# A transformer block with window attention on one core: the last head projected before its division, late loads spread over heads 6 to 10, more bias rows issued by GpSimd

## The edit

**Head 11.** Heads 8 to 10 alone go through `rd`, `spread` and `normalise` into `on1` (48 rows, a row of ones at partition 64, zeros elsewhere); their reciprocals no longer need head 11. SP issues the five output DMAs of head 10 as soon as it is copied, and head 11 has no output DMA: its copy in `osb`, undivided, is multiplied as it lies with `wl`, its 16 rows of the projection weight and a column that picks the denominator (`products_of_last`). The product has tokens on partitions, so DVE divides with one reciprocal of a column and a `scalar_tensor_tensor` per tile of 128 tokens, which adds the residual too. **Projection.** `projection_of_eight` and `projection_of_rest` add up in one PSUM bank, and one addition into `xres` serves both; the projection's bias is a row of `wp1` that meets the row of ones. Units 2 to 7 of the projection of heads 0 to 7 move from behind head 11's sums into `projection(c)`; `projection(3)` moves behind `hidden(0)`, and `shift_of_hidden` behind `projection(1)`. **Norm.** The inverse square root is a power on POOL, ACT normalises instead of POOL, and Gelu's table is loaded ahead. **Loads.** SP's late loads stand in the turns of heads 6 to 10, with x in four pieces; POOL zeroes padding at head 6, and SP waits for that at head 7. For heads 8 to 11 the high bias rows of part 1 are issued by POOL instead of SP. The SBUF places of the late tiles change so that they are free at those heads. **Others.** `reciprocal_parts(0)` and `(1)` move behind the last maxima of their head; the two high parts of the hidden weights move from ACT's head 11 to its heads 9 and 10.

SP:

```diff
-                else:
+                elif part == 0:
...
+            def load_residual(c):
+                sp.dma_start(xres[:, 4 * c:4 * c + 4], x_tiles[:, 4 * c:4 * c + 4]).then_inc(x_late_in[c], 16)
...
+                if h == A8 - 2:
...
+                        sp.wait_ge(op_in[n % RING], operands_loaded(n, 0))
+                        sp.wait_ge(rest_in[n % RING], operands_loaded(n, 1))
+                    for dst, src in ((w10[:], mlp_w1[0:P]), (w11[0:C - P], mlp_w1[P:C]), (w11[C - P:P], mlp_w1[P:C])):
+                        sp.dma_start(dst, src).then_inc(s["hidden_in"], 16)
+                if h == A8 - 1:
+                    sp.wait_ge(s["wp_zero"], 4)
+                    for dst, src in ((sel_in[:], selector), (wp0[:], proj_w[0:P]), (wp1[0:L1], proj_w[P:P + L1])):
+                        sp.dma_start(dst, src).then_inc(s["late_in"], 16)
+                if h == A8:
+                    for l in range(2):
+                        sp.dma_start(rb[:, l], rows[l:l + 1].to_broadcast([P, C])).then_inc(s["late_in"], 16)
+                    load_residual(0)
+                if h == A8 + 1:
+                    load_residual(1)
+                    load_residual(2)
+                if h == HEADS - 2:
+                    load_residual(3)
+                    for j in range(4):
+                        sp.dma_start(wl[32 * j:32 * j + KD, j, 0:C], proj_w[KD * LAST:C]).then_inc(s["wl_in"], 16)
+                    sp.wait_ge(s["rden_ready"], 2)
...
                     for k in range(2):
...
-            sp.wait_ge(s["osb_ready"], HEADS)
-            for n, (dst, src) in enumerate(output_rows(HEADS - 1)):
-                sp.dma_start(dst, src).then_inc(s["last_out_in"] if n else s["last_den_in"], 16)
+                    sp.dma_start(w2t[:], mlp_w2.rearrange("(m p) c -> p m c", p=P)).then_inc(s["w2_in"], 16)
+            sp.wait_ge(s["osb_ready"], LAST)
+            for n, (dst, src) in enumerate(output_rows(LAST - 1)):
+                sp.dma_start(dst, src).then_inc(s["ten_out_in"] if n else s["ten_den_in"], 16)
             sp.wait_ge(s["rden_ready"], 3)
```

POOL (GpSimd):

```diff
+                        for l in range(1 - part, 2):
+                            pool.dma_start(qop[h % RING].bitcast(F32)[R_BIAS + 2 * a_ + l:R_MASK:4, c0:c1],
+                                           bias4[r0:r0 + n * (WS - 1) + 1:n, l, c0:c1]
...
+            def zero_late_weights():
...
+                for n, part in enumerate((wl[:], wp1[32:64], wp1[64:P])):
+                    g.memset(part, 0.0).then_inc(s["wp_zero"], 1)
+                    pool.wait_ge(s["wp_zero"], n + 1)
+                g.tensor_copy(wl[:, :, C], ident[:, KD:P:32]).then_inc(s["wp_zero"], 1)
+                pool.wait_ge(s["wp_zero"], 4)
...
+                if h == A8 - 2:
+                    zero_late_weights()
...
+                if h == A8:
+                    pool.wait_ge(s["late_in"], N_LATE)
+                    g.tensor_tensor(wp1[C - P:C - P + 1], rb[C - P:C - P + 1, 0], vshift[C - P:C - P + 1], ALU.add
+                                    ).then_inc(s["rb_ready"], 1)
+                    pool.wait_ge(s["rb_ready"], 1)
...
+                pool.wait_ge(low_in[n % RING], low_biases_loaded(n, 0))
+                pool.wait_ge(low_rest_in[n % RING], low_biases_loaded(n, 1))
+            for n, (r0, r1, value) in enumerate(((32, 64, 0.0), (64, P, 0.0), (64, 65, 1.0))):
+                g.memset(on1[r0:r1], value).then_inc(s["p_zero"], 1)
+                pool.wait_ge(s["p_zero"], 3 + n)
             for c in range(NCH):
+                n = slice(4 * c, 4 * (c + 1))
+                pool.wait_ge(s["expo_ready"], 1)
+                pool.wait_ge(s["st2_var"], c + 1)
+                g.tensor_tensor(rstd[:, n], var[:, n], expo[:], ALU.pow).then_inc(s["st2_std"], 1)
+                pool.wait_ge(s["st2_std"], c + 1)
+                g.tensor_tensor(nmr[:, n], std[:, n], rstd[:, n], ALU.mult).then_inc(s["st2_rstd"], 1)
...
-            store_heads_output(HEADS - 2)
...
-                g.tensor_scalar(xn2[:, t], xres[:, t], rstd[:, t:t + 1], nmr[:, t:t + 1],
-                                ALU.mult, ALU.add).then_inc(s["xn2_ready"], 1)
```

ACT:

```diff
+            def last_output():
+
+                i = osb[:, LAST % 2].rearrange("p (i h w) -> p i h w", i=2, h=H)
+                act.wait_ge(o_in[LAST % 2], 5 * 16 * (LAST // 2))
+                act.wait_ge(s["pv_done"], 4 * LAST + 2)
+                a.copy(i[:, :, 0:WS, 0:WS], ps[:, 6, 0:2 * WIN].rearrange("p (i h w) -> p i h w", i=2, h=WS)
+                       ).then_inc(s["osb_ready"], 1)
+                act.wait_ge(s["pv_done"], 4 * LAST + 4)
+                r = ps[:, 7, 2 * WIN:QUAD].rearrange("p (i t) -> p i t", i=2)
+                a.copy(i[:, :, 0:WS, WS:W], r[:, :, 0:SIDE].rearrange("p i (h w) -> p i h w", h=WS))
+                a.copy(i[:, :, WS:H, :], r[:, :, SIDE:REST].rearrange("p i (h w) -> p i h w", w=W)
+                       ).then_inc(s["osb_ready"], 1)
...
-                    if h == HEADS - 1 and gi == 3:
-                        hidden_weights_high()
+                    if gi == 3 and h == LAST - 2:
+                        hidden_weights_high(w10h, w10, G2A)
+                    if gi == 3 and h == LAST - 1:
+                        hidden_weights_high(w11s, w11, G2B)
...
-                n = slice(4 * k, 4 * (k + 1))
-                act.wait_ge(s["st2_var"], k + 1)
-                a.activation(std[:, n], var[:, n], ACT.Sqrt).then_inc(s["st2_std"], 1)
...
+            last_output()
+            act.wait_ge(s["expo_ready"], 1)
+            a.activation(table[:], expo[:], ACT.Gelu)
+
+            def second_normalise(c):
+
+                act.wait_ge(s["st2_rstd"], c + 1)
+                for t in range(4 * c, 4 * c + 4):
+                    a.activation(xn2[:, t], xres[:, t], ACT.Identity, scale=rstd[:, t:t + 1],
+                                 bias=nmr[:, t:t + 1]).then_inc(s["xn2_ready"], 1)
...
+            second_normalise(0)
             second_channels(0)
-            second_std(2)
-            second_std(3)
+            second_normalise(1)
...
+                    if m == 4 and c + 2 < NCH:
+                        second_normalise(c + 2)
```

DVE:

```diff
-                if h in (HEADS - 3, HEADS - 2):
-                    k = h - HEADS + 3
-                    for par in range(2):
-                        dve.wait_ge(o_in[par], 5 * 16 * 2 * (k + 1))
-                    reciprocal_parts(k)
...
+                if h in (HEADS - 3, HEADS - 2):
+                    k = h - HEADS + 3
+                    for par in range(2):
+                        dve.wait_ge(o_in[par], 5 * 16 * 2 * (k + 1))
+                    reciprocal_parts(k)
...
-            def residual_of_eight(u):
...
+            for par in range(2):
+                dve.wait_ge(o_in[par], 5 * 16 * (LAST // 2))
+            dve.wait_ge(s["ten_den_in"], 16)
+            reciprocal_parts(2)
...
+                dve.wait_ge(x_late_in[c], 16)
                 for u in (2 * c, 2 * c + 1):
                     dve.wait_ge(s["pr_done"], u + 1)
...
-                    dve.wait_ge(s["res_ready"], u + 1)
-                    v_.tensor_tensor(xres[:, 2 * u:2 * u + 2], ps[:, 2 + u % 4, 0:2 * C].rearrange("p (k c) -> p k c", k=2),
-                                     xres[:, 2 * u:2 * u + 2], ALU.add).then_inc(s["x2_ready"], 1)
+                    v_.tensor_tensor(xres[:, 2 * u:2 * u + 2], ps[:, u % 2, 0:2 * C].rearrange("p (k c) -> p k c", k=2),
+                                     xres[:, 2 * u:2 * u + 2], ALU.add).then_inc(s["xa_ready"], 1)
+                for u in (2 * c, 2 * c + 1):
+                    dve.wait_ge(s["pl_done"], u + 1)
+                    products = ps[:, 4 + u % 2, 0:2 * (C + 1)].rearrange("p (k c) -> p k c", k=2)
+                    v_.reciprocal(r11[:, 2 * u:2 * u + 2], products[:, :, C]).then_inc(s["r11_ready"], 1)
+                for u in (2 * c, 2 * c + 1):
+                    dve.wait_ge(s["xa_ready"], u + 1)
+                    dve.wait_ge(s["r11_ready"], u + 1)
+                    products = ps[:, 4 + u % 2, 0:2 * (C + 1)].rearrange("p (k c) -> p k c", k=2)
+                    for k in range(2):
+                        t = 2 * u + k
+                        o = v_.scalar_tensor_tensor(xres[:, t], products[:, k, 0:C], r11[:, t:t + 1], xres[:, t],
+                                                    ALU.mult, ALU.add)
+                    o.then_inc(s["x2_ready"], 1)
...
+                v_.tensor_scalar(std[:, n], mv[:, n, 0], -1.0, None, ALU.mult)
                 v_.tensor_scalar(var[:, n], mv[:, n, 1], EPS, None, ALU.add).then_inc(s["st2_var"], 1)
-            def second_rstd(c):
...
+            dve.wait_ge(s["ten_out_in"], 4 * 16)
+            dve.wait_ge(s["p_zero"], 5)
             normalise(1, 0)
             normalise(1, 1)
             residual(0)
             normalise(1, 2)
-            second_rstd(0)
             residual(1)
+            dve.wait_ge(s["b1_done"], 1)
```

(84 more changed lines are left out.)

206 lines of the change are left out of this document (82 added, 124 removed).

## What the kernel has to compute

```python
h   = layer_norm(x, ln1_g, ln1_b)                    # padded with zeros to 28 x 28, cut into windows
q, k, v = split(win(h) @ qkv_w + qkv_b)              # 12 heads x 16
attn = softmax(q*scale @ k.T + bias_h + bias_w)      # relative position, from q
o   = attn @ v
x2  = x + (unwindow(o) @ proj_w + proj_b)
h2  = layer_norm(x2, ln2_g, ln2_b)
out = x2 + gelu(h2 @ mlp_w1 + mlp_b1) @ mlp_w2 + mlp_b2
```

## The kernel as it stood

| | |
|---|---|
| median of 3 runs | 299.33 us (298.6 to 302.65) |
| profiled execution | 298.07 us, of it 296.3 us span from first to last instruction |
| TensorE's mean granted clock | 0.925 of full speed |
| busy: PE / DVE / ACT / POOL | 259.4 / 164.6 / 128.5 / 92.7 us |

### One profiled run, no edit

The page is one execution under the profiler, slowest core; times in us unless marked ns, Lnnn a source line. Parts: engine busy times, 40 slices in busy tenths (PEclk is TensorE's granted clock), DMA queues, the critical chain, the costliest instruction groups (busy, mean ns, idle before and its releaser), DMA issues.

```text
span 296.3 us, 5322 instructions
## 1 busy us (share of the span) xinstructions
PE 259.4 (88%) x1980; PEld 201.0 (68%) x1980; DVE 164.6 (56%) x435; ACT 128.5 (43%) x233; POOL 92.7 (31%) x143
## 2 busy tenths in 40 slices
PE   0499979899969999999998995899788599999995
PEld 0445458897656777777775673468467478889995
DVE  4875476335686888887887782255499312011011
ACT  1244674433545776676665574352001653141300
POOL 7258480103000333324564412950057700000000
PEclk9999997999977999999998999569557999999999
DMA  6544003374712776777646648601000000101011
GB/s 183 158 120 115 5 2 81 75 173 117 164 39 67 167 175 164 189 183 189 165 134 165 154 82 244 184 19 31 0 0 1 0 2 0 53 2 53 0 55 53
DMA packets 22303, 27.90 MB, mean 94 GB/s; under 512 B 7147, under 2 KB 18515, under 8 KB 22277
## 3 DMA queue, kind: packets, MB, share of 16 engines
q1 hardware_dynamic: 19477, 24.90, 33.3%
q0 software_dynamic: 2272, 2.46, 3.5%
q10 hardware_dynamic: 528, 0.20, 0.3%
HBM read 5.81 MB, written 1.57 MB: 25 GB/s over the span
## 4 chain that ended last, share of the span: by engine, by line
PE 63%; DVE 11%; SPq 10%; DMA 6%; ACT 4%; issue 3%; ACTq 2%; DVEq 0%
PE ps L1289 11%; PE ps L1274 9%; PE ps L977 7%; PE ps L1012 6%; PE ps L1131 5%; PE ps L1067 4%; PE ps L1107 4%; DMA rd<-kst 3%; PE ps L1032 3%; SPq L345 2%; ACT pm L612 2%; DMA qop<-bias 2%; PE ps L1178 2%; DVE var L906 2%; SPq L382 2%
## 5 line engine op out<-in xcount | busy, mean ns | idle before, releaser
L799 DVE TENSOR_REDUCE nmax<-ps 98x2 f32<-98x392 f32 x96 | 52.9, 565 | 24.3 <-PE ps L1067 22.6
L612 ACT ACTIVATE pm<-ps 98x784 f32<-98x784 f32 x48 | 38.9, 825 | 22.7 <-PE ps L1107 22.7
L1067 PE MATMUL ps<-kop,qop 126*98 126x196 f32 x192 | 37.7, 282 | 3.4 <-DMA qop<-bias 1.7
L1067 PEld LDWEIGHTS ps<-kop,qop 126*98 126x98 f32 x192 | 26.3, 171 | 10.3 <-DVE nmax L799 4.1
L1289 PE MATMUL ps<-w2t,gl 128*128 128x192 f32 x192 | 31.7, 326 | 0.0
L1289 PEld LDWEIGHTS ps<-w2t,gl 128*128 128x128 f32 x192 | 31.4, 190 | 0.3
L1107 PE MATMUL ps<-qop,kop 128*98 128x196 f32 x192 | 28.2, 272 | 3.0 <-DMA qop<-shift 2.3
L675 ACT ACTIVATE gl<-ps,b 128x512 f32<-128x512 f32 x24 | 16.4, 688 | 26.5 <-PE ps L1274 26.1
L477 POOL DMA_DIRECT2D den<-osb x11 | 7.1, 643 | 63.1 <-ACT osb L625 63.1
L1107 PEld LDWEIGHTS ps<-qop,kop 128*98 128x98 f32 x192 | 23.1, 180 | 5.0 <-DMA qop<-shift 2.6
L1131 PE MATMUL ps<-pm,v_main 128*17 128x196 f32 x384 | 23.3, 365 | 3.1 <-ACT pm L612 3.0
(11 more groups left out here) (132 smaller groups left out, 458.8 us busy)
## 6 DMA issues: line engine op xcount, KB each, us to landing
qop<-bias SPq DMA_DIRECT2D x8, 343.0 KB
qop<-hl SPq DMA_DIRECT2D x12, 196.0 KB
kop<-hl SPq DMA_DIRECT2D x12, 196.0 KB
bias<-in_x SPq DMA_DIRECT2D x4, 384.0 KB, 4.6
xres<-in_x SPq DMA_DIRECT2D x2, 768.0 KB, 7.9
out<-xn SPq DMA_DIRECT2D x8, 192.0 KB, 2.0
kop<-kst SPq DMA_DIRECT2D x3, 477.8 KB
ot<-osb POOLq DMA_DIRECT2D x44, 32.0 KB, 2.2
```

What stands on the lines that cost most here:

```text
L612: a.activation(pm[0:HALF, gi], ps[0:HALF, b0:b0 + 2, 0:2 * WIN], ACT.Exp).then_inc(s["exp_done"], 1)
L799: v_.tensor_reduce(nmax[0:HALF, h % 2, 2 * n:2 * n + 2], ps[0:HALF, bank, 0:2 * WIN].rearrange("p (t k) -> p t k", t=2), AX.X, ALU.max, ne ...
L1067: o = mm(ps[0:HALF, bank, WIN * t:WIN * (t + 1)], q[0:R_MAX, WIN * n + HALF * t:WIN * n + HALF * (t + 1)], kk[0:R_MAX, WIN * n:WIN * (n + ...
```

## Measured

The edit saved 4.3% of the run time.

The changed kernel takes 285.69 us (median of 4 runs, 284.22 to 291.87) against 299.32 (298.6 to 302.65): a ratio of 0.9565, 95% interval 0.9496 to 0.9634. The profiled execution has a span of 284.0 us and took 285.82. The forecast was 284.0, in a range of 279 to 291. The total fits better than its terms do, which the profile shows one by one.

A forecast was written before the change was run, and what follows sets the result against it. It took the matmul chain from 233.69 us on as the bound, and before it waits and gaps that halve PE's clock. 192.7 + 18 + 69.7 + 0.5 = 280.9 us of span, plus 1.8 and 1.3, gave 284.0; range 279 to 291.

The forecast's parts named there:

- the 0.5 us for heads 6 to 10: ACT's high hidden weights moved from head 11 to heads 9 and 10: 0.5 us on the path, from 0 to 1.9.
- Part 1: Before spread(1, 0): reciprocals without head 11 remove the 8.8 us between the last sums and spread(1, 0).
- Part 2: Head 11 starts 3.4 us earlier without its shift-row gap; clock may stay up, spread(1, 0) at 192.7 instead of 208.81.
- (a): Rival: head 11 still runs at half clock, giving 287 us; chance 0.30.
- Part 3: From spread(1, 0) to hidden(0): 18 us after a gap, 17 without, from 18.3; DVE counted at 15.5, power and product 0.4.
- Part 4: From hidden(0) to the end: 69.7 us against 69.2, table and square-root wait gone, matmuls moved in.
- Rival (b): ACT's Identity not in Gelu's table set, so normalisations cost table loads: 5 us more, 289; chance 0.05.
- Part 5: Heads 6 to 10: SP's saved bias issues and its added load issues come to 0, bounds -2 and +4.
- rival (c): SP's inserted loads or their traffic hold heads 9 to 11, clock falls between: 4 to 8 us, 288 to 292; chance 0.12.

The follow-up runs named there:

- e6: e3 with rd of heads 8 to 10 fetched only after head 11's sums have been copied as well; 293.23 us.
- e3: Changed kernel with all late loads back at heads 9 and 10 behind all operands, hidden weights' high parts in head 11; 285.15 us, ratio 0.9467.
- e11: e3 with two x pieces and w2t issued after head 10's output DMAs, w10, w11 and wl after head 11's shift row landed; 283.01 us, ratio 0.9455.
- after again in group 3: The changed kernel unchanged, run once more as yardstick on the third group's chip; 289.37 us, ratio 0.9709.
- e2: Changed kernel with SP, not POOL, issuing part 1's high bias rows again; 289.19 us, ratio 0.9651.
- e12: e11 with POOL's memsets of on1 waiting for DVE's last partial maxima and selector copy; 285.41 us, ratio 0.9564.
- e9: Changed kernel with w10 and w11 loaded behind rd of heads 0 to 7, their high parts taken in head 11; 289.87 us, ratio 0.964.
- e1: Changed kernel with the w10 and w11 loads (768 KB) two heads later in SP's queue, head 8 instead of 6; 288.12 us, ratio 0.960.
- e5: Kernel before the change, with only part 1's high bias rows issued by POOL instead of SP; 297.33 us, ratio 0.9895.
- e4: Changed kernel with POOL's memsets of on1 waiting until DVE's small casts are done; 289.62 us, ratio 0.9677.

## Looking back

### Why the prediction was right, and where it wasn't

The time was right, 284.0 forecast and 285.69 measured, but part of that is luck: the span is 3.1 us off (280.9 forecast, 284.0 measured), and 1.3 us that the sum adds for the median over the profiled execution didn't come (here the median is 0.1 below it). Heads 6 to 10 cost 5 us more than forecast, and 1.9 of that came back behind them. The terms on the span, the 0.5 us for heads 6 to 10 put at the front:

| step | forecast | measured | off |
|---|---|---|---|
| `sums(10, 4)` starts (181.24 before) | 181.7 | 186.7 | +5.0 |
| to `spread(1, 0)` | 11.5 | 11.2 | -0.3 |
| to `hidden(0)` | 18 | 16.4 | -1.6 |
| to the end | 69.7 | 69.6 | -0.1 |

The signs that the prediction set itself are divided as well. No gap of over 1 us ahead of head 11's first weights, clock 1.00 in head 11 and no table load after Gelu's came true. Two that were to make it wrong came too: idle time before the scores of head 9 (3.70 us) and `hidden(0)` later than 214 us (214.36). `spread(1, 0)` is 10.9 us earlier, not 12 to 16.

- **Part 1 was right.** `rd` for heads 8 to 10 is just about the last thing that `spread(1, 0)` waits for (1.03 us), and it starts 2.8 us behind `sums(11, 4)`, where 10.6 us went by before. It was issued at 194.40 and used at 197.92, 3.5 us on, against my 4.1. e6 takes this edit back in e3 and gets the wait back.
- **Part 2 was right in kind.** Head 11's gap went and the clock stayed up, so (a) fell for this kernel. e3 and e11 show the mechanism: with the shift row behind four pieces of x come the gap and half clock, and 6 us of head 11 hang on it. I took POOL's memsets as hidden; they weren't quite, 0.72 us by the cast. ACT's weights cost nothing that shows.
- **Part 3: the sum was right and the working half.** The 15.5 us counted for DVE were nearer the 16.4 than the 18 that I took for a half clock after a gap: there was none in this profile. Where half clock came, the stretch is 18.0 to 18.5 (after again in group 3, e2, e3, e11, e12) and 19.7 in e9. The power cost 1.05 us and its product 0.20, together 1.25 and not 0.4, inside my bounds of 0.2 and 3.
- **Part 4 was right**: 69.6 to 69.7 us in every kernel of the changed form, whatever came ahead. Rival (b) fell with it: no table load after the one at 197.29.
- **Part 5 is the term that failed: I took 0 (+0.5), with bounds of -2 and +4, and it is +5.5 at `sums(10, 4)`.** I counted SP's issue time, in which the new loads and the bias rows handed to POOL nearly cancel, and wrote that DMA's 0.73 in 182 to 184 us "leaves room". That window was the wrong one: it stands in a stretch of gap. In 144 to 158 us, where the loads go, the share was 0.64 as a mean, and 768 KB more than the next head's operands brought it to 0.98; PE then gets its operands 5.7 us after their issue. Moving w10 and w11 (e1, e9) takes the gap from head 9 and leaves one at head 11, and of the edits tried only taking all of the loads out of these heads (e3, e11 and e12) removes both. This is rival (c) in one place: 4 to 8 us, which I gave 0.12 by itself, without seeing that it could come together with a better tail. Had the heads cost 0.5, the same span would be 279.0 (284.0 - 5.0).
- What I weighed as a rule against the change (the Trainium skill, DMA: Bandwidth & Descriptors, section Issuing engines are not separate DMA queues) agrees with these runs: another issuer saved issue time where that was the limit (e5 against the kernel before, heads 1 to 10 by 2.4 us), and nothing that shows in the total of the changed kernel (e2).

So the gain is that of the last head's projection and the work behind it, less what the spread loads cost. POOL's issuing is worth 1.4 us by itself in the kernel before (e5); what it is worth in the changed one stays open. From `sums(10, 4)` to the end it is 115.1 us before, 116.1 in e5 and 104.6 in e3: 10.5 to 11.5 us for all that the change does there apart from the loads' places. Of these e6 gives 4.8 to the fetch that doesn't wait for head 11; the projection's order, the power and ACT's normalisation weren't tried one by one. How much of the 5.5 us of part 5 is waiting and how much the clock behind it I can't split exactly: the wait is 3.70 us, and the clock is at 0.78 in 152 to 154 us and at 0.50 from 154 to 162.

### What to carry to other kernels

Before a load is moved into a busy stretch, add its bytes to what the DMA engines carry there, in windows of the stretch itself; issue time says nothing of it, and here small rows behind or beside 1.1 to 1.5 MB of bulk landed 3 to 4 us later than without. So look for the next small, urgent row after the one that you free: in e1, e9 and e11 the wait moved there. A division that needs all heads' sums can be taken out of the last head's path by scaling after the projection.

### What the runs showed of the chip

- **A small row lands later behind bulk loads.** A 12 KB shift row took 5.97 us from issue to landing behind the four pieces of x (e3, head 11), 7.08 beside three of them (after again in group 3, head 10), and 3.01 with two of the four gone and the next loads held back (e11); the 64 KB of `rd` took 2.82 us on quiet engines (the changed kernel) and 5.69 behind 1.3 MB (e11).
- **POOL's memset holds DVE's copy in SBUF.** A cast of 120x4 takes 0.17 us alone and 1.77 beside a memset, the selector's 0.27 and 1.87; e4 and e12 show both short once the memsets wait. The Trainium skill, SBUF — State Buffer, section SBUF: two separate sides, has the port pair that the two engines share as an exclusive lock, held for the whole instruction; these rows agree, each cast being held for about one of the three memsets (5.55 / 3 = 1.85 us).
- **Behind a gap the granted clock was at half for some microseconds, and a wait of 1 us went either way.** After the 3.70 us at 153.75 it was at half until 162 us; after e11's 4.75 us, which ended at 191.39, at 196. A wait of 1.03 us at `spread(1, 0)` left it at 1.00 in one profile (the changed kernel) and was followed by half clock in another (0.98 us, after again in group 3: 0.71 in 200 to 202 us, 0.50 in 202 to 204). In e3 it was at 0.50 in 208 to 210 us with no wait of PE over 0.8 us since 183 us, so a gap isn't the only thing that goes before a fall.
